# Copying the attention band into the score banks on ScalarE instead of multiplying it in on TensorE, with new instruction orders on all five engines

## The chip, the cores and the metric

The kernel runs on all 8 cores of one Trainium2 chip. Each core takes one of 8 batch entries (256 tokens of 128 features) and needs nothing from the others. The metric is the device time of the slowest core in microseconds. Before the change the median of three runs was 304.09 us (303.8 to 305.05).

## What is computed

A post-norm block of softmax attention, then six layers of windowed attention and a gated feed-forward, then another norm. Cut from the reference; what the change touches is `mask` in `local_attention`:

```python
def local_attention(q, k, v):           # 16 heads of 64, window w = 32
    ...                                 # each window of 32 queries sees its own and the previous 32 keys
    mask = (it < jb) | (it > jb + w) | (jb == -1)
    sim = jnp.einsum('bhwie,bhwje->bhwij', bq, bk2) * QK_SCALE
    sim = jnp.where(mask, -jnp.finfo(sim.dtype).max, sim)
    attn = jax.nn.softmax(sim, -1)
    ...
for i in range(DEPTH):                  # DEPTH = 6
    x = attn_layer(shift_tokens(x), Wqkv[i], q_scale[i], k_scale[i], Wo[i]) + x
    x = ffn_layer(shift_tokens(x), ln_g[i], ln_b[i], W1[i], b1[i], W2[i], b2[i]) + x
```

`attn_layer` projects q, k and v, norms q and k, multiplies them by rotary tables, runs the windowed attention and projects out; `ffn_layer` is a norm, two projections (one goes through GELU), their product, and a projection down.

## The kernel before

A core's 256 tokens are two tiles, t0 and t1, of 128 tokens on 128 partitions. Everything is fp32 but the mask. Each tile owns four banks of TensorE's output memory: psA and psB take the q and k projections, then the scores and later the weighted values of heads 0 to 7 (psA) and 8 to 15 (psB); psT takes transposes; psC takes the v projection, P transposes and everything of 128 columns. So in a row of order or profile a 0 or 1 behind a bank's name is the tile.

**Prologue.** The first attention block runs pair by pair of heads (L505 projections, L526 scores, L536 weighted values, L545 output). TensorE first spreads a bias row with two matmuls (L510) that wait for its load.

**One layer of one tile.** TensorE projects q and k in two halves (L619) and v in two halves (L628). ScalarE squares the projections (L851) and stores v (L844). VectorE multiplies by the tables out of the bank (L1078, L1080) and sums the squares (L1086); GpSimd adds (L465) and scales (L476). TensorE transposes (L634), ScalarE stores the transposes (L860, and L867 and L868 for k). **The mask**: `mask(l, t, h)`, L647, one bf16 matmul of 128x512, multiplies an identity by the band (0 where a key is seen, -1e30 where not) and starts the accumulation in the bank; `score` (L658, 16 small matmuls) adds onto it. VectorE takes maxima and shifts (L1102, L1108), ScalarE takes exp (L874), TensorE transposes the weights P, ScalarE stores them (L880), TensorE multiplies by V (L677). V first goes through 6 DMAs for t0 and 10 for t1 (L421, L410) that SyncE issues. Then come the norming of the context (L1126), its transposes, the output projection (L694), the residual (L1132), the norm (L597, L830, L1049, L601), the gain (L1137), up projections (L703), GELU (L898), product (L1144), down projection (L709) and next x (L1150). ScalarE changes its function table between the exp set and the GELU set (L760).

**What sets the order.** Every engine runs its instructions strictly in program order. That order comes from tables of numbers, one per kind of operation: `over_beats` counts beats, a layer starts every 8000, tile t1 `LAG` beats after t0, and where the beat equals a number of a table that operation is written for that layer, tile and half. Only the order of the numbers matters, not their distance. `stage(l)` picks the row of a table: 0 for the first layer, 2 for the last, 1 for those between. Before the change nearly all tables are `3 * (row,)`: all six layers have one order. Operations of t0 in a layer are interleaved with those of t1 in the same layer and, at the seam, with t1's end of the layer before.

`halve_consts` (L942, L943) makes the bf16 identity and band once, on VectorE in the prologue. `stay_busy` (L496) writes warm-up matmuls that nothing reads.

Of the kernel before, what the change touches and what calls it, by code (L numbers as in the profile page):

```python
# [15 lines left out]
BF16 = mybir.dt.bfloat16  # L16
# [5 lines left out]
PARTS = 128  # L22
# [46 lines left out]
LAG = 2524  # L69
FIRST_BEAT, END_BEAT = -864, 8889  # L70
PROJECT_QK = (
# [3 lines left out]
PROJECT_V = 3 * (((1296, 1848), (584, 1504)),)  # L75
TURN_QK = (
# [3 lines left out]
MASK = 3 * (((2536, 3056), (1784, 4384)),)  # L80
SCORE = 3 * (((3400, 4144), (3312, 4592)),)
SHIFT = (
    ((3456, 4184), (3632, 5024)),
    ((3456, 4184), (3632, 5016)),
    ((3456, 4184), (3632, 5016)))
TURN_P = 3 * (((4160, 4888), (4528, 5048)),)
PV = 3 * (((4496, 5656), (4880, 5376)),)
TURN_C = 3 * (((5648, 6024), (5056, 5880)),)
WO_AT = 3 * (((6200, 6248), (6216, 6368)),)
CENTRE = 3 * ((6680, 6664),)  # L90
TURN_XN = 3 * ((7296, 7136),)
UP = 3 * (((7408, 7520), (7800, 7808)),)
DOWN = 3 * ((7736, 7992),)
SQUARE = 3 * (((664, 688, 1392, 1648), (344, 360, 632, 1504)),)
STORE_V = (
    ((1592, 2112), (840, 2152)),
    ((1592, 2120), (840, 2152)),
    ((1592, 2112), (840, 2152)))
STORE_QK = 3 * (((2392, 3040, 3192, 3624), (2584, 3864, 4056, 4648)),)
EXP = 3 * (((3672, 5272), (4520, 5136)),)  # L100
STORE_P = (
    ((4704, 5960), (4944, 5608)),
    ((4680, 5960), (4944, 5608)),
    ((4704, 5992), (4944, 5608)))
STORE_C = 3 * (((6560, 6600), (5944, 6224)),)
SQUARE_DEV = 3 * ((7224, 6544),)
GELU = 3 * ((7952, 7144),)
ROTATE = (
# [1140 lines left out]
```

## Time and profile before

| | us |
|---|---|
| median of 3 runs | 304.09 |
| the profiled execution, as timed | 305.75 |
| its span on the slowest core (core 1), first to last instruction | 304.0 |
| spans of the 8 cores | 300.0 to 304.0 |
| prologue, up to the first L619 | 46.8 |
| first layer of t0, first L619 to first L619 of the next layer | 38.3 |
| a middle layer | 40.1 (one of them 41.7) |
| last layer up to t1's last weighted values (L677) | 39.2 |
| from there to the end | 17.6 |

The views are read so: a page gives the busy time of each engine; windows give busy time in stretches of the span, where the stretches here are cut at TensorE's first L619 of each layer; a timeline lists instructions in order, with the idle time in front of them and what ended it in brackets. An "x2" in a timeline row of fp32 matmuls often counts the passes of one written matmul.

### The profile page before, as it was taken

How to read it: one execution, taken by the hardware profiler on the slowest of the kernel's cores; microseconds unless marked ns; L12 is line 12 of the kernel's file. 1: busy time of each engine (PE TensorE's matmuls, PEld its weight loads, DVE VectorE, ACT ScalarE, POOL GpSimd, SP SyncE). 2: the span in 40 equal slices, each digit the busy share in tenths (PEclk: the TensorE clock that was granted, in tenths of full speed). 3: DMA queues.
4: the chain of work that ended last, by engine and by line, in shares of the span. 5: the costliest groups of instructions: out<-in, count | busy, mean ns of one | idle time of the engine just before them, and what ended most of it. 6: DMA issues, size and time to landing. Idle time of an engine off the chain costs nothing.

```text
span 304.0 us, 7504 instructions; the slowest of 8 cores (300.0 to 304.0 us)
## 1 busy us (share of the span) xinstructions
PE 275.4 (91%) x2796; PEld 191.0 (63%) x2796; DVE 226.0 (74%) x540; ACT 218.4 (72%) x529; POOL 132.9 (44%) x137
## 2 busy tenths in 40 slices
PE   6999997799899998999978999989999899998883
PEld 5655573368765586755766556866558675567672
DVE  3257737797779995799947889777999578996725
ACT  1579833986769875698945799676987569896454
POOL 9400084786016880158730368601678005873000
PEclk9999999999999999999999999999999999999999
DMA  5999400329401299007592034950164200722000
GB/s 137 305 298 278 145 0 2 93 64 187 110 3 47 61 197 216 6 2 176 112 243 67 0 97 130 205 166 0 26 171 114 80 2 1 192 61 66 2 0 17
DMA packets 17894, 31.00 MB, mean 102 GB/s; under 512 B 2881, under 2 KB 4673, under 8 KB 17858
## 3 DMA queue, kind: packets, MB, share of 16 engines
q1 hardware_dynamic: 17712, 30.48, 40.0%
q8 instruction: 22, 0.36, 0.5%
q14 instruction: 14, 0.11, 0.2%
q10 hardware_dynamic: 146, 0.04, 0.1%
HBM read 19.37 MB, written 0.13 MB: 64 GB/s over the span
## 4 chain that ended last, share of the span: by engine, by line
PE 75%; DVE 10%; ACT 9%; issue 4%; DMA 1%; DVEq 0%; ACTq 0%
PE psT L634 11%; PE psC L694 7%; PE psA L619 7%; PE psB L619 5%; PE psC L628 5%; PE psB L677 4%; PE psC L709 4%; PE psA L658 4%; PE psC L634 3%; PE psA L703 3%; PE psC L536 3%; PE psB L703 2%; ACT kT L868 2%; PE psA L677 2%; PE psB L658 2%
## 5 line engine op out<-in xcount | busy, mean ns | idle before, releaser
L465 POOL TENSOR_TENSOR arena<-arena 128x512 f32<-128x512 f32 x48 | 61.1, 1273 | 85.1 <-DVE arena L1080 84.6
L476 POOL TENSOR_TENSOR arena<-arena,rn 128x512 f32<-128x512 f32 x48 | 49.8, 1043 | 23.0 <-DVE rn L1097 21.6
L634 PE MATMUL psT<-ident,arena 128*128 128x128 f32 x288 | 42.8, 276 | 1.5 <-DVE arena L1126 1.0
L634 PEld LDWEIGHTS psT<-ident,arena 128*128 128x128 f32 x288 | 33.2, 141 | 14.9 <-issue 8.9
L760 ACT ACT_TABLE_LOAD x27 | 34.6, 1283 | 3.0 <-DVE arena L934 2.6
L868 ACT COPY kT<-psT 64x512 f32<-64x512 f32 x48 | 27.9, 580 | 8.6 <-PE psT L634 8.5
L1086 DVE TENSOR_REDUCE n<-arena 128x8 f32<-128x512 f32 x48 | 31.4, 675 | 0.3 <-ACT arena L851 0.3
L619 PE MATMUL psA<-wqkv,XS 128*128 128x512 f32 x48 | 25.7, 617 | 6.1 <-issue 3.2
L851 ACT ACTIVATE arena<-psA 128x512 f32<-128x512 f32 x24 | 14.2, 592 | 18.3 <-PE psA L619 17.5
L694 PE MATMUL psC<-arena,rest 128*128 128x128 f32 x192 | 24.7, 281 | 1.4 <-issue 1.4
L619 PE MATMUL psB<-wqkv,XS 128*128 128x512 f32 x48 | 25.2, 606 | 0.4 <-DVE arena L1080 0.4
L628 PE MATMUL psC<-wqkv,XS 128*128 128x512 f32 x48 | 24.6, 593 | 0.0
L694 PEld LDWEIGHTS psC<-arena,rest 128*128 128x128 f32 x192 | 23.3, 191 | 1.8 <-issue 1.5
L874 ACT ACTIVATE arena<-arena 128x512 f32<-128x512 f32 x24 | 15.2, 634 | 11.5 <-DVE arena L1108 11.4
L1078 DVE TENSOR_TENSOR arena<-psA,tables 128x512 f32<-128x512 f32 x24 | 16.5, 687 | 8.2 <-ACT arena L851 8.1
L461 POOL TENSOR_TENSOR tables<-rotary,scales 128x512 f32<-128x512 f32 x6 | 7.4, 1273 | 28.1 <-DVE Vs L968 28.1
L860 ACT COPY arena<-psT 128x512 f32<-128x512 f32 x24 | 14.1, 589 | 7.4 <-PE psT L634 7.4
L1114 DVE TENSOR_REDUCE sums<-arena 128x8 f32<-128x512 f32 x24 | 16.4, 684 | 2.5 <-ACT arena L874 2.3
L851 ACT ACTIVATE arena<-psB 128x512 f32<-128x512 f32 x24 | 14.3, 597 | 4.0 <-PE psB L619 3.3
L1078 DVE TENSOR_TENSOR arena<-psB,tables 128x512 f32<-128x512 f32 x24 | 16.5, 686 | 0.3
L1132 DVE TENSOR_TENSOR XR<-psC,XS 64x128 f32<-64x128 f32 x24 | 6.9, 289 | 12.7 <-PE psC L694 12.6
L1080 DVE TENSOR_TENSOR arena<-psA,tables 128x512 f32<-128x512 f32 x24 | 16.3, 680 | 0.0
(122 smaller groups left out, 601.8 us busy)
## 6 DMA issues: line engine op xcount, KB each, us to landing
wqkv<-wqkv_dram SPq DMA_DIRECT2D x36, 256.0 KB, 5.1
Vw<-arena SPq DMA_DIRECT2D x72, 128.0 KB, 2.4
rest<-rest_dram SPq DMA_DIRECT2D x12, 256.0 KB, 5.8
rest<-rest_dram SPq DMA_DIRECT2D x6, 341.0 KB, 3.7
Vw<-arena SPq DMA_DIRECT2D x24, 64.0 KB, 3.3
rest<-rest_dram SPq DMA_DIRECT2D x6, 192.0 KB, 4.8
scales<-scales_dram SPq DMA_DIRECT2D x1, 768.0 KB, 12.9
arena<-vw_dram SPq DMA_DIRECT2D x2, 256.0 KB, 7.0
```

The costliest lines, as they stand in the source:

```text
L465: nc.gpsimd.tensor_tensor(qs[t][j], qs[t][j], qc[t][j % 2], ALU.add).then_inc(added[t], 1)
L476: nc.gpsimd.tensor_tensor(heads(qs[t][j]), heads(qs[t][j]), rn[t][:, HALF_HEADS * j:HALF_HEADS * j + HALF_HEADS].unsqueeze(2) .to_broadcas ...
L619: nc.tensor.matmul(psAB[t][j % 2][:, :], XS[:, l, tokens(t)], wqkv[:, l % 2, at:at + HALF], start=True, stop=True).then_inc(proj_done[t], 1)
L628: nc.tensor.matmul(psC[t][:, :], XS[:, l, tokens(t)], wqkv[:, l % 2, at:at + HALF], start=True, stop=True).then_inc(projv_done[t], 1)
L634: mm = nc.tensor.transpose(bank[:, 128 * c:128 * c + 128], source[:, 128 * c:128 * c + 128], ident[:, :])
L658: mm = nc.tensor.matmul(looks(bank[WINDOW * i:WINDOW * i + WINDOW, 128 * c:128 * c + 128]), qT[t][:, HALF_PAIRS * h + c, WINDOW * i:WINDOW ...
L694: mm = nc.tensor.matmul(psC[t][:, 0:128], rest[:, l % 2, WO + DIM * c:WO + DIM * c + DIM], cT[t][:, c, :], start=c == 0, stop=c == PAIRS - 1)
L760: nc.scalar.preload_act_table_set(name)
L851: nc.scalar.activation(squares[t][j % 2], psAB[t][j % 2][:, :], ACT.Square).then_inc(squared[t], 1)
L868: last = nc.scalar.copy(kT[t][rows, chunks, a, front[t]:front[t] + PARTS], source[rows])
L1078: nc.vector.tensor_tensor(heads(qc[t][j % 2]), heads(bank[:, :]), cos.unsqueeze(1).to_broadcast([PARTS, HALF_HEADS, HEAD]), ALU.mult).then ...
L1086: nc.vector.tensor_reduce(n2[t][:, HALF_HEADS * j:HALF_HEADS * j + HALF_HEADS], heads(squares[t][j % 2]), AX.X, ALU.add).then_inc(summed[t ...
```

## The change

- `mask` moves from TensorE's program to ScalarE's: a `copy` of the fp32 band, broadcast over 8 heads, from SBUF into the 128x512 bank. It waits for the same semaphore as before (VectorE has read the projection out of the bank). The `score` matmuls are unchanged and add onto what the copy left. The score waits for the store of the k transposes, which ScalarE does after the copy.
- `halve_consts`, the bf16 identity and band and their semaphore go. ScalarE waits once for the constants' load.
- All order tables are new, `LAG` too (2524 to 2364), and now differ between the first layer, the middle ones and the last. The prologue's hand-written order changes on TensorE, ScalarE and VectorE. Counts of all other instructions stay, but ScalarE's table loads go from 27 to 25.

```diff
-LAG = 2524
-FIRST_BEAT, END_BEAT = -864, 8889
+LAG = 2364
+FIRST_BEAT, END_BEAT = -7920, 13809
...
-MASK = 3 * (((2536, 3056), (1784, 4384)),)
+MASK = (
+    ((744, 3272), (2512, 3408)),
+    ((1752, 2648), (2848, 4144)),
+    ((1728, 2920), (2176, 5152)))
...
-            def mask(l, t, h):
-
-                pe.wait_ge(sin_done[t], 4 * l + h + 3)
-                nc.tensor.matmul(psAB[t][h][:, :], ident_h[:, :], band_h[:, t].rearrange("p h k -> p (h k)"), start=True, stop=False, skip_group_check=True)
-
...
             pe.wait_ge(warm_cleared, 1)
             stay_busy(psT[0], WARM_START)
+            project1(0)
             spread_vb(0)
-            project1(0)
-            spread_vb(1)
             project1(1)
             score_pair1(0)
             values1(0)
             project1(2)
+            spread_vb(1)
+            values1(1)
             project1(3)
...
+            act.wait_ge(consts_in, 16 * 4)
+
...
+            def mask(l, t, h):
+
+                act.wait_ge(sin_done[t], 4 * l + h + 3)
+                nc.scalar.copy(looks(psAB[t][h][:, :]), band[:, t].unsqueeze(1).to_broadcast([PARTS, HALF_HEADS, LOOK]))
...
-            def halve_consts():
-                dve.wait_ge(consts_in, 16 * 4)
-                nc.vector.tensor_copy(ident_h[:, :], ident[:, :]).then_inc(halves_ready, 1)
-                nc.vector.tensor_copy(band_h[:], band[:].unsqueeze(2).to_broadcast([PARTS, TILES, HALF_HEADS, LOOK])).then_inc(halves_ready, 1)
```

**ScalarE, a middle layer.** This is the place where t0's k transposes are stored (`kT`) for its scores, while t1's projections are squared (L851 before, L938 after). Before:

```order
L891 ACTIVATE guess20<-guess0 128x16
L851 ACTIVATE arena<-psA1 128x512
L851 ACTIVATE arena<-psB1 128x512
L867 COPY kT1<-psT0 64x4x32
L868 COPY kT0<-psT0 64x4x128
L867 COPY kT1<-psT0 64x4x32
L868 COPY kT0<-psT0 64x4x128
L851 ACTIVATE arena<-psA1 128x512
L860 COPY arena<-psT0 128x512
L844 COPY arena<-psC1 128x4x2x64
```

After:

```order
L983 ACTIVATE guess20<-guess0 128x16
L943 COPY psA0<-band 128x512
L938 ACTIVATE arena<-psA1 128x512
L959 COPY kT1<-psT0 64x4x32
L960 COPY kT0<-psT0 64x4x128
L959 COPY kT1<-psT0 64x4x32
L960 COPY kT0<-psT0 64x4x128
L938 ACTIVATE arena<-psB1 128x512
L931 COPY arena<-psC1 128x4x2x64
L931 COPY arena<-psC0 128x4x2x64
L943 COPY psB0<-band 128x512
L952 COPY arena<-psT0 128x512
```

Both masks of t0 now stand in this run of copies, and the store of t0's second v half (`psC0`), which stood ahead of it, has moved into it.

**TensorE, start of the first layer.** L619 and L628 (after: L712 and L721) are the q/k and v projections. Before:

```order
L619 MATMUL psA0<-wqkv,XS 128x512
L619 MATMUL psB0<-wqkv,XS 128x512
L619 MATMUL psA0<-wqkv,XS 128x512
L628 MATMUL psC0<-wqkv,XS 128x512
L619 MATMUL psB0<-wqkv,XS 128x512
L628 MATMUL psC0<-wqkv,XS 128x512
L634 MATMUL psT0<-ident,arena 128x128 x4
L647 MATMUL psA0<-band_h,ident_h 128x512
L619 MATMUL psA1<-wqkv,XS 128x512
```

After:

```order
L712 MATMUL psA0<-wqkv,XS 128x512
L712 MATMUL psB0<-wqkv,XS 128x512
L712 MATMUL psA1<-wqkv,XS 128x512
L721 MATMUL psC1<-wqkv,XS 128x512
L721 MATMUL psC0<-wqkv,XS 128x512
L712 MATMUL psB1<-wqkv,XS 128x512
L712 MATMUL psA0<-wqkv,XS 128x512
L712 MATMUL psB0<-wqkv,XS 128x512
L727 MATMUL psT0<-ident,arena 128x128 x4
```

Three projections of t1 now stand ahead of the second half of t0's.

**TensorE, end of the last layer.** L677 (after: L765) is t1's last product with V, L709 (L797) t0's down projection, L694 (L782) the output projection, L597 (L690) the norm's first matmul. Before:

```order
L709 MATMUL psC0<-hid0,rest 128x128 x3
L677 MATMUL psB1<-Vw1,arena 32x128 x16
L634 MATMUL psT1<-ident,arena 128x128 x4
L694 MATMUL psC1<-arena,rest 128x128 x8
L597 MATMUL psC0<-centre,xg0 128x128
L597 MATMUL psC1<-centre,XR 128x128
```

After:

```order
L765 MATMUL psB1<-Vw1,arena 32x128 x16
L782 MATMUL psC0<-arena,rest 128x128 x4
L727 MATMUL psT1<-ident,arena 128x128 x4
L782 MATMUL psC1<-arena,rest 128x128 x4
L690 MATMUL psC0<-centre,XR 128x128
L782 MATMUL psC1<-arena,rest 128x128 x4
L690 MATMUL psC1<-centre,XR 128x128
```

Half of t0's output projection, its norm and its whole feed-forward have moved from ahead of t1's last product with V to behind it.

## Rows read from the trace of the kernel before

**Rows 1.** The page: busy time of each engine, and TensorE's granted clock in 40 slices.

```profile
PE 275.4 (91%) x2796; PEld 191.0 (63%) x2796; DVE 226.0 (74%) x540; ACT 218.4 (72%) x529; POOL 132.9 (44%) x137
PEclk9999999999999999999999999999999999999999
```

**Rows 2.** Windows by stage: us, busy of each engine, clock, DMA share, GB/s.

```profile
46.80:62.00 15.20, 11.58 (x38) 4.95 (x40) 11.30 (x23) 10.33 (x22) 8.99 (x10) 1.00 0.20 53
46.80:85.10 38.30, 33.20 (x382) 21.99 (x382) 29.54 (x65) 27.43 (x61) 19.16 (x20) 1.00 0.41 91
85.10:125.21 40.11, 37.89 (x424) 26.57 (x423) 33.01 (x76) 31.05 (x70) 19.19 (x20) 1.00 0.46 100
...
247.13:286.37 39.24, 36.82 (x392) 25.70 (x391) 32.10 (x73) 31.03 (x70) 19.20 (x20) 1.00 0.24 63
286.37:304.00 17.63, 10.29 (x102) 8.93 (x101) 8.06 (x28) 7.91 (x20) 0.00 (x0) 0.96 0.03 7
```

**Rows 3.** Groups by line, shapes apart: busy us, mean ns, idle before.

```profile
L874 ACT ACTIVATE arena<-arena 128x512 f32<-128x512 f32 x24 | 15.2, 634 | 11.5 <-DVE arena L1108 11.4
...
L860 ACT COPY arena<-psT 128x512 f32<-128x512 f32 x24 | 14.1, 589 | 7.4 <-PE psT L634 7.4
...
L647 PE MATMUL psA<-band_h,ident_h 128*128 128x512 bf16 x12 | 4.6, 380 | 0.0
```

**Rows 4.** TensorE's timeline in a middle layer: start us, duration, what.

```profile
139.72 0.38 PE L647 MATMUL psB<-band_h,ident_h 128*128 128x512 bf16 x1
139.94 1.02 PE L628 MATMUL psC<-wqkv,XS 128*128 128x512 f32 x2
...
147.47 0.38 PE L647 MATMUL psA<-band_h,ident_h 128*128 128x512 bf16 x1
147.96 1.08 PE L677 MATMUL psA<-Vw,arena 128*32 128x128 f32 x32
...
160.75 0.33 PE L601 MATMUL psC<-ident,xn 128*128 128x128 f32 x1 [0.80 <-DVE xn L1049]
...
178.16 0.38 PE L647 MATMUL psA<-band_h,ident_h 128*128 128x512 bf16 x1
179.18 1.10 PE L619 MATMUL psA<-wqkv,XS 128*128 128x512 f32 x2 [0.64 <-issue]
```

**Rows 5.** Windows in one middle layer, columns as in rows 2.

```profile
137.50:149.20 11.70, 11.59 (x132) 7.09 (x133) 10.93 (x23) 10.30 (x27) 9.17 (x11) 1.00 0.61 145
149.20:162.00 12.80, 10.35 (x176) 8.54 (x174) 8.28 (x21) 6.80 (x17) 4.49 (x4) 1.00 0.96 212
```

**Rows 6.** SyncE's timeline: the issue of t0's V relayout in a middle layer.

```profile
136.01 3.62 SPq L421 DMA_DIRECT2D Vw<-arena  x6
```

**Rows 7.** The page's DMA issues: KB each, median us to landing.

```profile
Vw<-arena SPq DMA_DIRECT2D x72, 128.0 KB, 2.4
```

**Rows 8.** TensorE's timeline, first layer: waits ahead of t0's second-half projections and later.

```profile
50.00 1.13 PE L619 MATMUL psA<-wqkv,XS 128*128 128x512 f32 x2 [1.25 <-DVE arena L1080]
...
60.47 1.12 PE L619 MATMUL psA<-wqkv,XS 128*128 128x512 f32 x2 [1.42 <-DVE arena L1080]
```

**Rows 9.** TensorE's timeline, end of the last layer.

```profile
286.37 1.08 PE L677 MATMUL psB<-Vw,arena 128*32 128x128 f32 x32
...
288.89 2.00 PE L694 MATMUL psC<-arena,rest 128*128 128x128 f32 x16
...
294.94 0.93 PE L703 MATMUL psA<-xg,rest 128*128 128x128 f32 x6 [0.28 <-DVE xg L1137]
...
296.98 1.00 PE L709 MATMUL psC<-hid,rest 128*128 128x128 f32 x6 [0.44 <-DVE hid L1144]
```

**Rows 10.** ScalarE's timeline in the tail: GELU of t1.

```profile
295.91 0.87 ACT L898 ACTIVATE gate<-psA,cols 128x128 f32<-128x128 f32 x3 [1.57 <-PE psA L703]
```

**Rows 11.** TensorE's timeline in the prologue: the bias row, then the first projection.

```profile
6.12 2.08 PE L510 MATMUL psA<-arena,warm 128*128 128x512 f32 x2 [1.73 <-DMA arena<-vb_dram]
7.99 1.60 PE L505 MATMUL psA<-arena 128*128 128x256 f32 x4
```

More of the change, by code:

```diff
@@ new lines @@
+TURN_QK = (
[3 rows of a table added]
+MASK = (
+    ((744, 3272), (2512, 3408)),
+    ((1752, 2648), (2848, 4144)),
+    ((1728, 2920), (2176, 5152)))
+SCORE = (
+    ((1760, 2816), (1352, 3832)),
+    ((1960, 2944), (1952, 3584)),
+    ((3728, 4632), (2912, 3976)))
+SHIFT = (
+    ((592, 2288), (1456, 3896)),
+    ((2880, 3560), (2792, 4392)),
+    ((4616, 5608), (3529, 3872)))
+TURN_P = (
+    ((2057, 3896), (3040, 4272)),
+    ((3080, 3600), (2960, 4440)),
+    ((4840, 5624), (3736, 5440)))
+PV = (
+    ((3656, 4144), (4008, 5160)),
+    ((3448, 4104), (3592, 5128)),
+    ((5144, 5856), (4752, 5664)))
@@ new lines @@
+TURN_C = (
+    ((3897, 5472), (4704, 5712)),
+    ((3896, 4592), (4984, 5720)),
+    ((5720, 7848), (5496, 5800)))
+WO_AT = (
+    ((5504, 5992), (5792, 6032)),
+    ((4792, 4848), (5752, 5832)),
+    ((6904, 8096), (5888, 7664)))
+CENTRE = (
+    (6272, 6280),
+    (5240, 6136),
+    (8968, 7856))
+TURN_XN = (
+    (6376, 6912),
+    (6224, 6752),
+    (10488, 8832))
+UP = (
+    ((6688, 7032), (7120, 7144)),
+    ((6328, 6408), (6792, 6848)),
+    ((10608, 11848), (9632, 9968)))
+DOWN = (
+    (7496, 7224),
+    (7384, 7200),
+    (13200, 12040))
@@ new lines @@
+SQUARE = (
[3 rows of a table added]
+STORE_V = (
+    ((-2496, 2192), (-6040, -1360)),
+    ((960, 2248), (-408, 1424)),
+    ((2224, 3496), (1736, 2920)))
+STORE_QK = (
[3 rows of a table added]
+EXP = (
+    ((4032, 5152), (3304, 4456)),
+    ((3712, 4976), (4224, 5152)),
+    ((5544, 7464), (6072, 6816)))
+STORE_P = (
+    ((4432, 5184), (4288, 4856)),
+    ((4304, 5424), (4992, 5240)),
+    ((6424, 8272), (6720, 6880)))
+STORE_C = (
+    ((5416, 6016), (5112, 5512)),
+    ((6024, 6504), (5248, 5872)),
+    ((8840, 9256), (6984, 7680)))
+SQUARE_DEV = (
+    (6792, 5944),
+    (6760, 6128),
+    (10048, 8040))
@@ new lines @@
+GELU = (
+    (6976, 6904),
+    (7592, 6824),
+    (11528, 9168))
+ROTATE = (
[3 rows of a table added]
+SUM_SQUARES = (
[3 rows of a table added]
+MAX = (
+    ((280, 2232), (1112, 2824)),
+    ((2696, 3552), (2760, 4104)),
+    ((4144, 5088), (3528, 3840)))
+SUM_WEIGHTS = (
+    ((2152, 3448), (1912, 4800)),
+    ((3616, 4736), (3072, 4800)),
+    ((4952, 6064), (3688, 4744)))
+RECIP = (
+    ((2448, 3632), (2440, 5336)),
+    ((4184, 4760), (3368, 5024)),
+    ((5488, 6648), (3800, 4800)))
+NORM_CTX = (
+    ((3384, 3912), (4496, 5408)),
+    ((4264, 5048), (4936, 5048)),
+    ((5720, 6880), (4672, 4872)))
@@ new lines @@
+RESID = (
+    (4688, 5960),
+    (5296, 5960),
+    (7288, 5872))
+NORMAL = (
+    (6672, 6768),
+    (6648, 6544),
+    (8624, 7600))
+GAIN = (
+    (6832, 6848),
+    (6960, 6608),
+    (9168, 8088))
+HIDDEN = (
+    (6904, 7312),
+    (7336, 7248),
+    (10544, 8600))
+OUT = (
+    (7232, 7608),
+    (7360, 7712),
+    (11224, 9208))
+ADD = (
[3 rows of a table added]
+SCALE_QK = (
[3 rows of a table added]
+LAST_CENTRE = 9424, 7272
+LAST_SQUARE_DEV = 4360, 3824
+LAST_NORMAL = 5824, 6624
+LAST_SUM = 3232, 1864
+GUARD = (
+    ((-7200, -1384), (-5016, 2376)),
+    ((-1448, -24), (408, 1585)),
+    ((-1384, 1048), (-88, 4992)))
@@ L147 @@
+LAST_DEV_STEPS = (4696, 5368, 5480), (4064, 5000, 6400)
 LAY_OUT_V = (
[L148 to L153 removed]
+    (1624, 6864),
+    (2712, 3480),
+    (2352, 8392))
+CROSS_V = (
+    (6392),
+    (576),
+    (-48))
+LOAD_REST = (304, 876, 1448, 2020)
+LOAD_WQKV = (2508, 3080, 3652, 4224, 4796, 5368)
 def constants():
@@ L909, in beat @@
                     square(l, t, SQUARE[c][t].index(s))
+                if s in MASK[c][t]:
+                    mask(l, t, MASK[c][t].index(s))
                 if s in STORE_QK[c][t]:
@@ L972, in _ @@
             store_v1(0)
+            recip1_head(0, 0)
             max_head1(0, 1)
```

150 lines of the change are left out of this document (50 added, 100 removed), and 39 rows, old and new, of tables (ADD, NORM_STEPS, PROJECT_QK, ROTATE).

## The prediction

> **What bounds the kernel now.** First the page: TensorE is busy 91% of the span, VectorE 74%, ScalarE 72%, GpSimd 44%, and TensorE's granted clock is full in all 40 slices [rows 1]. An average says little here, so next the windows by stage. In a middle layer of 40.11 us TensorE is busy 37.89 and ScalarE 31.05 [rows 2]: TensorE sets the pace, with some 2.2 us of waits, all in the chains of norm and feed-forward (0.80 and 0.64 us are two of them [rows 4]). At the ends it is otherwise. In the first 15.2 us of the first layer TensorE works 11.58 us, because only t0 has begun, and after t1's last product with V the remaining 17.63 us hold 10.29 us of it, warm-up matmuls among them [rows 2]. So there are two questions: what does TensorE gain in the middle layers by losing the masks and does ScalarE have room for them there, and what do the new orders do with the two ends. Last I read windows inside one middle layer. Where t0's scores meet t1's projections, TensorE is busy 11.59 of 11.70 us and ScalarE 10.30; in the 12.80 us behind it ScalarE works only 6.80 [rows 5]. ScalarE's room is behind that stretch, not in it.
>
> **What the change removes.** 24 mask matmuls, four in each layer. The row says 380 ns each [rows 3], but that is a matmul's length through the array; the next one starts 0.22 us behind it (139.72 to 139.94), and at a change of shape 0.49 us (147.47 to 147.96) [rows 4]. So a mask costs TensorE 0.22 us, at most 0.49: 24 x 0.22 = 5.3 us in all, 0.88 in a layer, of which not all is on the path. The one at 178.16 stands in front of a wait of 0.64 us for t1's next x [rows 4]: without it the wait starts earlier and ends when it did, so it is worth nothing. Making the bf16 constants costs VectorE two casts in the prologue, where TensorE is the one who is busy; I take nothing for them.
>
> **What it adds.** 24 copies of 128x512 fp32 from SBUF into a bank on ScalarE. The trace has no such direction. Nearest are bank to SBUF, 589 ns, and SBUF to SBUF, 634 ns [rows 3]. I take 0.59, as for the copy with one side in a bank, with 0.4 to 0.65 as bounds: 14.2 us in all, 2.36 in a layer. ScalarE then works 31.05 + 2.36 = 33.4 us of a layer, 84% of 40. As a total it fits. The Trainium skill (ScalarE: Activation LUTs, Step-by-step: what each stage is for) says that ScalarE reaches the accumulation banks with lower latency than SBUF; by that each copy would come out below the 634 ns of the SBUF row, which no row here can show for a write into a bank, and the sum would stand.
>
> **Where the copies stand in a middle layer.** By the order of the new kernel both masks of t0 stand in the full stretch, and t0's second v store has moved into it too, with its projection on TensorE. ScalarE's work there is then 10.30 + 2 x 0.59 + 0.59 = 12.1 us. TensorE's is 11.59, less two masks at 0.22, plus one projection of 0.86 (the 1.02 of 139.94 [rows 4], less the 0.16 by which a mask's 0.38 exceeds its 0.22): 12.0. Before, the same work would have been 11.70 + 0.86 = 12.56. If ScalarE runs without a hole, the stretch becomes 0.5 us shorter. If it keeps the holes that it has now (11.70 - 10.30 = 1.4), it takes 13.5 and the stretch is 0.9 longer. The scores wait for the k stores, which are queued behind the masks on ScalarE, and behind the scores come exp, transposes and the product with V. I take +0.1 for the stretch. The two masks of t1 fall into the 12.80 us where ScalarE is idle almost half of the time, and there TensorE gains 2 x 0.22 = 0.4. Together -0.3 us a layer, between -0.9 (all masks gained) and +0.7. Four middle layers: **-1.2 us** (-3.5 to +2.8).
>
> One queue deserves a look: SyncE's. The relayout of t0's V is issued from 136.01 for 3.62 us [rows 6] and lands 2.4 us later [rows 7], so at 142.0, and the first product with V starts at 147.96 [rows 4]: 5.9 us of slack. Its v store now comes some 5 us later in ScalarE's order (behind the table load, the norm's three small steps, a mask, four k copies and three squares or stores, where it stood ahead of all of these). The slack is nearly used up, not overdrawn; I cost it at nothing, and it belongs to what could make the stretch longer. The other new places of SyncE's loads move only weights, which have a layer of slack.
>
> **First layer.** Of 15.20 us TensorE waits 3.6, in four gaps of which 1.25 is the first and 1.42 the last [rows 2, 8]. Now three projections of t1 stand in the first gap. VectorE is busy 11.30 of these 15.2 us [rows 2], and GpSimd's tables are ready as before, so t0's own chain gets no shorter; what is gained is that t1 is further along when t0's scores begin. I move t1's two projections that stood behind the scores ahead of them: 1.7 us of TensorE work out of the full part, and 0.3 for the masks as in a middle layer. **-2.0 us**, between 0 (VectorE or ScalarE become the bound) and -4.5 (all gaps filled, all masks gained).
>
> **Last layer and tail.** From t1's last product with V to the last instruction it is now 17.63 us [rows 2]; order can't shorten this chain. But it starts at 286.37 [rows 9] because TensorE has done all of t0 first. The new order moves behind it half of t0's output projection (half of 2.00), two groups of up projections (0.93 - 0.16, say 0.7 each), the down projection (1.00 - 0.16) and two norm matmuls (0.2 each) [rows 4, 9]: 3.6 us. With 0.4 for masks, t1's last product comes 4.0 us earlier. The tail then holds two tiles: most of t0's work fits into its waits, but a GELU of 0.87 [rows 10], the product and the small norm steps come twice in one line. I count 1.5 us for them (0.9 for GELU, 0.6 for VectorE). **-2.5 us**, between 0 and -5 (the masks gained in full, the tail not longer). ScalarE's two table loads fewer are both in the tail, ahead of waits for TensorE; nothing for them.
>
> **Prologue.** TensorE's first real work waits for the bias row until 6.12 and the first projection starts at 7.99 [rows 11]. The projection goes first now, but behind its own loads, and TensorE is full from there on with the same work. **-0.2 us** (0 to -1.5).
>
> **Sum.** -1.2 - 2.0 - 2.5 - 0.2 = -5.9 us. The profiled execution has 304.0 us of span and 305.75 in all, so 1.75 lie around the span, which the change doesn't touch; it would become 299.85. The median of the runs is 1.66 below that execution: 304.09 - 5.9 = **298.2 us**.
>
> **Rivals.**
> (a) TensorE stays the only bound: all 24 masks are gained (-5.3), the gaps of the first layer are filled (-3.6), the tail brings 3.6 less 1.5, the prologue 0.5: 304.09 - 11.5 = 292.6. For it: 84% of ScalarE is room, and a new order may spread the holes. Against it: the stretch in which ScalarE is already busy 10.30 of 11.70.
> (b) ScalarE becomes the bound in that stretch: it keeps its holes, and each layer is 0.9 us longer; 6 x 0.9 = +5.4. The ends still bring, but in them the same stretch exists, say -1.5 each: 304.09 + 5.4 - 3.0 = 306.5. It decides as soon as the holes of 1.4 us remain and the ends bring less than 3.9 us together. For it: the late v store pushes the V relayout against the product with V.
> (c) The middle layers bring nothing and the ends little, because VectorE, with 11.30 of 15.20 us at the start, and the longer tail take it back: 1.0 us in all, 303.1.
>
> **How the numbers follow.** Forecast 0.57, (a) 0.2, (b) 0.11, (c) 0.12. A difference of 0.5%, 1.5 us, is about what a measurement of this kernel can tell from none. The range reaches from just below (a) to above (c) and leaves out (b): 291.5 to 304.5. Faster by over 0.5% are the forecast, (a) and a little of (c): 0.79; within 0.5%: 0.10; slower: 0.11.
>
> **What would show it.** In the profile after: a middle layer of 39.8 us between first projections; ScalarE at 33.4 us in it and close to full where t0's scores are made, TensorE waiting there for k stores for the first time; the band copies at 0.59 us; in the first layer TensorE's waits below 2 us in the first 15; the last product with V about 4 us earlier against the span's start of that layer and a tail of 19 instead of 17.6 us. It is wrong if the first product with V waits for DMA, if the copies take over 0.65 us, or if the middle layers change by more than 1 us either way. A lower granted clock, now 0.96 only in the tail [rows 2], would be a cause that none of the steps has.

## The result, and the profile after

The median of the four runs of the changed kernel is 308.2 us, against 304.13 of the kernel before. Some executions of any of these kernels fall in a slower state, with a lower granted clock on one die or both (here one, of 315.1 us), so every ratio below compares the other executions alone, while a median takes in all. The ratio is 1.0099, 95% interval 1.0058 to 1.014, and the three other runs are 305.98, 307.47 and 308.92 us. The change makes the kernel slower by 1%; forecast were 298.2 us, and the range ended at 304.5.

The profiled execution of the changed kernel took 305.98 us, 2.2 under that median and 1.5 under the middle one of those three, while that of before was 1.66 above its own. The two pages therefore stand closer together than the medians. The page of after, busy time and granted clock, the lines that answer to [rows 1]:

```profile
PE 274.4 (90%) x2772; PEld 189.1 (62%) x2772; DVE 227.9 (75%) x538; ACT 227.9 (75%) x551; POOL 132.1 (43%) x137
PEclk9999999899999999999999999999999999999999
```

TensorE is busy 1.0 us less, ScalarE 9.5 more. The 24 copies of 0.59 would make 14.2, but in the rows of run 7 below the next one starts 0.52 us behind a copy, which makes 12.5, and two of the table loads, of 1.28 each, are gone. The clock has a dent in slice 8, 53 to 61 us, which was not there before. The windows by stage of core 7, as [rows 2] (us, busy of PE, PEld, DVE, ACT, POOL, then clock, DMA share, GB/s):

```profile
44.30:59.50 15.20, 12.82 (x44) 5.66 (x48) 12.46 (x26) 12.49 (x28) 10.13 (x12) 0.95 0.00 1
44.30:85.29 40.99, 34.24 (x378) 22.69 (x378) 29.75 (x65) 29.78 (x65) 19.01 (x20) 0.96 0.36 85
85.29:125.70 40.41, 37.80 (x420) 26.06 (x419) 33.52 (x76) 32.84 (x74) 19.12 (x20) 1.00 0.42 113
...
166.91:208.45 41.54, 38.25 (x419) 26.24 (x419) 33.13 (x76) 32.96 (x74) 19.09 (x20) 1.00 0.40 110
...
249.10:284.27 35.17, 32.51 (x361) 21.88 (x365) 30.35 (x64) 29.17 (x65) 18.94 (x20) 1.00 0.21 54
284.27:304.20 19.93, 13.27 (x130) 12.10 (x130) 10.64 (x37) 9.12 (x27) 0.00 (x0) 0.99 0.03 7
```

The first layer is 40.99 us (38.30 before), the middle ones 40.4 to 41.5 (40.11), the last 35.17 (39.24), the tail 19.93 (17.63). One core is not enough here, because the stages now differ from core to core. So I read the same five stages from TensorE's timeline of all eight cores, in this and in every later run; the table gives the mean of the eight cores in us (the middle layers: mean of one, and lowest and highest of the 32).

| profiled execution | first L619 at | first layer | a middle layer | last layer | tail | last |
|---|---|---|---|---|---|---|
| before | 46.0 | 38.24 | 40.17 (40.10 to 41.69) | 39.30 | 17.55 | 301.8 |
| after | 44.1 | 39.82 | 40.95 (40.40 to 41.77) | 35.21 | 19.98 | 302.9 |
| difference | -1.9 | +1.6 | +3.1 for four | -4.1 | +2.4 | +1.1 |

So the ends bring 3.6 us together, and the five full layers take 4.7 (1.6 and 3.1). Where in a middle layer? First the same stretch as in [rows 5], from 10.46 us before to 1.24 us behind the start of t0's first product with V:

```profile
97.86:109.56 11.70, 11.05 (x130) 6.46 (x129) 10.90 (x23) 11.10 (x28) 9.38 (x10) 1.00 0.36 86
109.56:122.30 12.74, 11.37 (x185) 9.49 (x184) 9.53 (x23) 8.93 (x19) 3.49 (x4) 1.00 0.83 216
```

ScalarE works 11.10 of 11.70 us (10.30 before) and TensorE 11.05 (11.59): the two have changed places. TensorE's and then SyncE's timeline at the end of that stretch:

```profile
107.39 0.60 PE L727 MATMUL psT<-ident,arena 128*128 128x128 f32 x4
108.32 1.08 PE L765 MATMUL psA<-Vw,arena 128*32 128x128 f32 x32 [0.33 <-DMA Vw<-arena]
```

```profile
102.26 4.15 SPq L514 DMA_DIRECT2D Vw<-arena  x6
106.53 1.17 SPq L503 DMA_DIRECT2D Vw<-arena  x2
```

The six transfers that lay V out anew leave from 102.26 on, and the product with V waits for them. [Rows 6] and the 147.96 of [rows 4] gave them 12 us; now it is 6.1. In this core the wait is 0.33 us, and by itself it cost nothing: this layer is of the shortest kind (40.41), and where V is in time TensorE waits the same 0.33 us there for the store of P (core 0's last middle layer, 40.44). In the others it is up to 1.53 in the middle layers, for example in core 3, and 2.42 in its first layer, at t1's product, which then also runs at half clock:

```profile
77.62 1.94 PE L765 MATMUL psA<-Vw,arena 128*32 128x128 f32 x32 [2.42 <-DMA Vw<-arena]
108.01 1.08 PE L765 MATMUL psA<-Vw,arena 128*32 128x128 f32 x32 [0.79 <-DMA Vw<-arena]
190.39 1.08 PE L765 MATMUL psA<-Vw,arena 128*32 128x128 f32 x32 [1.53 <-DMA Vw<-arena]
```

The chain of work that ended last, in the stretch around that product (start, length, what), shows the same from the other side. Before, no DMA of this kind stood in it. First core 7, then core 3 at the product that waited 1.53 us:

```profile
104.94 0.85 SPq L514
105.84 2.35 DMA Vw<-arena
108.32 1.08 PE psA L765 x32
```

```profile
186.16 4.19 DMA Vw<-arena
190.39 1.08 PE psA L765 x32
```

The transfer on which the product hangs took 2.35 us in one core and 4.19 in the other. In all, 18 of the 32 middle layers have such a wait, 2.0 us in a core on the mean. Less the 0.33 that is waited there in any case, that is 1.3 of the 3.1 us. Another 1.2 is what four layers of the shortest kind cost (40.41 against 40.11); which wait makes those 0.3 us a layer was not found.

The first layer answers to [rows 8]:

```profile
54.55 0.60 PE L727 MATMUL psT<-ident,arena 128*128 128x128 f32 x4
57.45 1.60 PE L712 MATMUL psB<-wqkv,XS 128*128 128x512 f32 x2 [2.30 <-DVE arena L1168]
58.98 1.93 PE L746 MATMUL psA<-kT,arena 128*32 128x128 f32 x32
```

The gaps of 1.25 and 1.42 us are one of 2.30 now, and behind it the granted clock is at the lower of its two levels, 1.2 GHz: the score matmuls take 1.93 us where 1.08 is usual. From 54 to 62 us the mean granted clock is 0.79 to 0.89 in five of eight cores and 1.00 in all eight before. The copies themselves are as expected, in the view of one tile (min/median/max ns):

```profile
L943 ACT COPY psA<-band x12: 581/582/612, 55.6 to 268.4; 128x512 f32<-128x512 f32 x12
L943 ACT COPY psB<-band x12: 581/611/628, 60.2 to 275.6; 128x512 f32<-128x512 f32 x12
```

The end answers to [rows 9, 10]: t1's last product with V (284.20), what now stands behind it, and the two GELUs that follow each other.

```profile
284.20 1.08 PE L765 MATMUL psB<-Vw,arena 128*32 128x128 f32 x32
285.21 1.16 PE L782 MATMUL psC<-arena,rest 128*128 128x128 f32 x8
```

```profile
293.68 0.88 ACT L990 ACTIVATE gate<-psA,cols 128x128 f32<-128x128 f32 x3 [0.87 <-PE psA L791]
295.45 0.88 ACT L990 ACTIVATE gate<-psA,cols 128x128 f32<-128x128 f32 x3 [0.90 <-PE psA L791]
```

And the prologue answers to [rows 11]: the projection comes first, and the bias row is there by the time it is wanted.

```profile
4.22 2.05 PE L598 MATMUL psA<-arena 128*128 128x256 f32 x4
6.06 1.38 PE L603 MATMUL psA<-arena,warm 128*128 128x512 f32 x2
```

### The profile page after: what moved, and what is told of

Read it like the earlier page. It is cut to its first block, busy times and chain, and to the rows that moved or that the text cites. A ratio compares the mean times of both kernels' runs of the same rounds, so it can differ in the third digit from the quotient of the medians.

```text
span 304.2 us, 7476 instructions; the slowest of 8 cores (301.4 to 304.2 us)
## 1 busy us (share of the span) xinstructions
PE 274.4 (90%) x2772; PEld 189.1 (62%) x2772; DVE 227.9 (75%) x538; ACT 227.9 (75%) x551; POOL 132.1 (43%) x137
## 4 chain that ended last, share of the span: by engine, by line
PE 57%; ACT 21%; DVE 12%; issue 5%; SPq 2%; DMA 2%; DVEq 0%; ACTq 0%
PE psT L727 8%; PE psC L782 7%; ACT kT L960 5%; PE psB L765 4%; PE psA L791 4%; ACT arena L938 3%; PE psA L712 3%; PE psA L746 3%; PE psC L797 3%; PE psC L629 3%; PE psC L727 3%; PE psB L791 3%; PE psT L589 2%; SPq L514 2%; ACT arena L931 2%
## 5 line engine op out<-in xcount | busy, mean ns | idle before, releaser
L727 PE MATMUL psT<-ident,arena 128*128 128x128 f32 x288 | 43.4, 278 | 1.6 <-ACT arena L952 0.7
L564 POOL TENSOR_SCALAR n<-n 128x16 f32<-128x16 f32 x24 | 5.9, 244 | 68.0 <-DVE n L1174 67.6
L712 PE MATMUL psB<-wqkv,XS 128*128 128x512 f32 x48 | 25.6, 617 | 2.3 <-DVE arena L1168 2.3
L712 PE MATMUL psA<-wqkv,XS 128*128 128x512 f32 x48 | 25.5, 612 | 1.4 <-issue 1.3
L938 ACT ACTIVATE arena<-psA 128x512 f32<-128x512 f32 x24 | 14.3, 595 | 15.2 <-PE psA L712 15.1
L782 PE MATMUL psC<-arena,rest 128*128 128x128 f32 x192 | 25.0, 281 | 0.0
L721 PE MATMUL psC<-wqkv,XS 128*128 128x512 f32 x48 | 24.1, 593 | 0.0
L782 PEld LDWEIGHTS psC<-arena,rest 128*128 128x128 f32 x192 | 23.3, 191 | 0.8 <-issue 0.4
L1166 DVE TENSOR_TENSOR arena<-psA,tables 128x512 f32<-128x512 f32 x24 | 16.5, 688 | 8.9 <-ACT arena L938 8.7
L952 ACT COPY arena<-psT 128x512 f32<-128x512 f32 x24 | 14.2, 592 | 7.8 <-PE psT L727 7.3
L1166 DVE TENSOR_TENSOR arena<-psB,tables 128x512 f32<-128x512 f32 x24 | 16.3, 681 | 0.3
L972 ACT COPY arena<-psC 128x512 f32<-128x512 f32 x24 | 14.0, 582 | 3.4 <-PE psC L727 3.3
L1168 DVE TENSOR_TENSOR arena<-psB,tables 128x512 f32<-128x512 f32 x24 | 16.4, 682 | 0.0
```

The costliest lines, as they stand in the source:

```text
L712: nc.tensor.matmul(psAB[t][j % 2][:, :], XS[:, l, tokens(t)], wqkv[:, l % 2, at:at + HALF], start=True, stop=True).then_inc(proj_done[t], 1)
L721: nc.tensor.matmul(psC[t][:, :], XS[:, l, tokens(t)], wqkv[:, l % 2, at:at + HALF], start=True, stop=True).then_inc(projv_done[t], 1)
L727: mm = nc.tensor.transpose(bank[:, 128 * c:128 * c + 128], source[:, 128 * c:128 * c + 128], ident[:, :])
L782: mm = nc.tensor.matmul(psC[t][:, 0:128], rest[:, l % 2, WO + DIM * c:WO + DIM * c + DIM], cT[t][:, c, :], start=c == 0, stop=c == PAIRS - 1)
L938: nc.scalar.activation(squares[t][j % 2], psAB[t][j % 2][:, :], ACT.Square).then_inc(squared[t], 1)
L1166: nc.vector.tensor_tensor(heads(qc[t][j % 2]), heads(bank[:, :]), cos.unsqueeze(1).to_broadcast([PARTS, HALF_HEADS, HEAD]), ALU.mult).then ...
```

## The experiments

The theory: (1) a mask on ScalarE costs more than it frees, because it stands ahead of stores that TensorE waits for; (2) in the new orders the late store of V makes the product with V wait for its transfer; (3) the first layer loses by the clock. The rival: the new orders lose by themselves and the masks are harmless. Ratios are to the kernel before on the same chip, with 95% intervals.

**1. The old order with all masks on ScalarE.** The kernel before, `mask` called in ScalarE's program at its old beats, the bf16 constants gone.

```diff
-                nc.tensor.matmul(psAB[t][h][:, :], ident_h[:, :], band_h[:, t].rearrange("p h k -> p (h k)"), start=True, stop=False, skip_group_check=True)
+                nc.scalar.copy(looks(psAB[t][h][:, :]), band[:, t].unsqueeze(1).to_broadcast([PARTS, HALF_HEADS, LOOK]))
```

> The kernel before with one thing changed: the mask is the ScalarE copy, at the same beats of the old tables. Theory 1 (the copies themselves cost, because two of them stand in a stretch in which ScalarE was busy 10.30 of 11.70 us): a middle layer grows from 40.1 to about 40.8 us and the time is 306 to 309. Theory 2 (the copies are harmless and the new orders cost): TensorE gains 3 x 0.22 us a layer, a middle layer takes 39.5 and the time is 300 to 301.5.

311.85 us, ratio 1.0174 (1.0121 to 1.0227). Most middle layers take 40.66, the mean is 40.86. The first layer grows as well, from 38.24 to 40.38 on the mean. The masks alone, in an order not made for them, lose half a microsecond or more a layer and 2.1 us in the first. In none of its cores does a product with V wait for a DMA.

**2. The new orders with the masks on TensorE,** directly ahead of the scores.

> The changed kernel with its new orders, but the mask is the TensorE matmul again, put directly ahead of its scores. Theory 1 (the copies cost): ScalarE loses 14.4 us of work, a middle layer falls from 40.4 to 41.5 to below 40.1, and the time is 301 to 303. Theory 2 (the orders cost): 24 x 0.22 = 5.3 us come back onto TensorE and the time is 308 to 312.

One run alone can be compared, 307.09 us, so there is no ratio. By stages: first layer 40.34 on the mean (37.88 to 42.65), middle layers 40.60 at the least and 40.75 on the mean, last layer 35.9, tail 20.0. The new orders are slower than the old one in the middle without any mask on ScalarE, and the product with V waits for its transfer in all eight cores here too, in the fourth layer for 0.45 to 0.99 us. With the masks on ScalarE the best layer is 40.40, the mean 40.95. So in these orders the masks on ScalarE give the best layer 0.2 us and cost 0.2 on the mean: of the 3.1 us that the middle layers lost, 2.3 stand without them, by this one execution.

**3. The old kernel with the new prologue.** Only the order written by hand in the prologue is new.

> The kernel before with only the prologue's hand-written order of the changed kernel on TensorE, ScalarE and VectorE. Theory 1 (the prologue alone brings what the trace shows, the first q projection at 43.6 to 45.7 instead of 44.5 to 47.0 us after the start of a core): 2.0 to 2.8 us less, 301.3 to 302.1, the rest unchanged. Rival (cores differ by over 2 us in that moment in both traces, so it is the landing of the loads and no gain of the order): within 0.5 us of before.

304.14 us, ratio 0.9968 (0.9929 to 1.0006); first L619 at 44.4 us on the mean of the cores, all else as before. The span of the median core, on the mean of the runs, is 1.2 us shorter than that of before on the same chip (300.05 to 301.29). The prologue is worth 1.2, not 0.2, and not the 2.0 to 2.8 that I expected of this run; the ratio by itself isn't clear of 1.

**4. The changed kernel with idle matmuls in the gap of the first layer.**

```diff
+                if (l, t) == (0, 1) and s == PROJECT_QK[c][t][3]:
+                    stay_busy(psT[1], 8)
```

> The changed kernel plus 8 warm-up matmuls (1.8 us of TensorE) in the 2.3 us gap of the first layer, after which its clock was granted at half for 3.3 us. Theory A (the clock fell because of that gap, and the scores behind it are on the path): the clock stays full there and the first layer of t0 shrinks by 1.2 to 1.8 us, the time by 1.0 to 1.8. Theory B (ScalarE or VectorE set the first layer's pace there): the clock stays full but the time changes by less than 0.4 us.

310.74 us, ratio 1.0097 (1.0052 to 1.0141): nothing gained. The clock is at 1.00 from 54 to 62 us in all eight cores, so the gap was what lowered it there. But the first layer is still 38.9 to 43.4 us, 40.7 on the mean: TensorE reaches the product with V earlier and waits for the transfer instead, in core 1 for 1.80 us and then at a low clock:

```profile
66.18 1.80 PE L765 MATMUL psA<-Vw,arena 128*32 128x128 f32 x32 [1.80 <-DMA Vw<-arena]
```

**5. The changed kernel with t0's second store of V earlier,** and **6. the same with the idle matmuls.**

```diff
-    ((-2496, 2192), (-6040, -1360)),
-    ((960, 2248), (-408, 1424)),
+    ((-2496, 1003), (-6040, -1360)),
+    ((960, 1745), (-408, 1424)),
```

> The changed kernel with the second store of V of tile t0 moved ahead on ScalarE, by its beat, in the first and the middle layers (nothing else). Theory A (the late store of V eats the slack of the transfer that lays V out anew, and TensorE then waits for it): the waits of the first product with V for that transfer, 1.4 to 4.5 us in a core between 85 and 250 us, fall under 0.5 us; middle layers 40.4 in nearly all cores instead of 40.4 to 41.8; the time 1 to 2.5 us below the changed kernel's (some 304 to 306.5). Theory B (the waits come of the transfer itself, by chance of the queue, or the store that went ahead pushes the stores of k back): middle layers stay at 40.9 to 41.5 or more and the time at 307 to 309.

> The same, with the 8 idle matmuls ahead of t1's fourth q and k projection of the first layer. Theory A: with V early the matmuls that keep TensorE busy now show their whole worth: first layer 38.2 to 38.9 with the clock at 1.00 up to 85 us, the time another 0.5 to 1 us below the run without them (303 to 305.5). Theory B: the wait for V takes the place of the lost clock again, as in the run with the late store (first layer 38.9 to 43.4), no gain.

Run 5: 306.83 us, 1.0062 (1.0039 to 1.0086). No product with V waits for DMA any more, in none of the eight cores, but the middle layers are not 40.4: they are 40.55 to 41.18, 40.82 on the mean, and nearly alike in all cores. The time from t1's first projections to t0's first scores grew from 3.22 to 3.69 us (medians of 32). Moved ahead, the store of V pushes the k stores back. Both theories had half of it right: the wait for DMA came of the late store, and at the places tried ScalarE can't do the store for nothing. The first layer is 41.0 on the mean (39.2 to 43.1), longer than the 39.8 of the changed kernel, with the clock down again. Run 6: 305.54 us, 1.0011 (0.9992 to 1.0031). With V early the idle matmuls show their worth: first layer 38.46 to 38.67 in all eight cores (two of them still wait for t1's V, 0.52 and 1.16 us). In the last layer, whose order is that of the changed kernel, seven cores now wait 1.2 to 1.9 us for V, and it takes 35.9 for 35.2. The changed kernel's loss of 1% is gone; what is left is a kernel as fast as before.

**7. The old order with t1's two masks on ScalarE, 8. with t0's two, and 10. with t1's second alone.** The edit of run 1, under a condition on the tile and the half.

> The kernel before with only t1's two masks of each layer as copies of ScalarE, at their old beats; t0's masks stay on TensorE. Theory A (ScalarE bounds the stretch in which t0's scores are made and not the other one): middle layers 39.9 to 40.1, the time within 0.5 of before. Theory B (four or two copies cost the same wherever they lie, since ScalarE is 72% busy and each pushes its stores): half of the loss seen with all four, middle layers 40.4, the time 1.5 to 3 us above before.

> The kernel before with only t0's two masks of each layer as copies of ScalarE, at their old beats. Theory A: it has the whole loss of the run with all four: middle layers 40.6 to 40.7, the time 3 to 6 us above before, with the wait for the store of P (0.75 us) ahead of the product with V. Theory B: half of it, middle layers 40.4.

> The kernel before with only t1's second mask (heads 8 to 15) as a copy of ScalarE, at its old beat; t1's first mask stays on TensorE, so against the run with both of t1's it tells which of the two cost the 0.36 us a layer. Theory A (a copy costs by what is queued behind it: the first stood ahead of the store of P that the product with V waits for, the second stands in an idle stretch of ScalarE): middle layers 40.1, ratio 1.00, TensorE's wait ahead of the product with V back at 0.33 us. Theory B (each copy costs a share, some 0.2): middle layers 40.3, the time 1 us above before.

| masks on ScalarE | middle layer, us | first layer, mean | ratio |
|---|---|---|---|
| none (before) | 40.11 | 38.24 | 1 |
| t1's two (7) | 40.47 (+0.36) | 38.76 | 1.0071 (1.0046 to 1.0097) |
| t0's two (8) | 40.31 (+0.20) | 40.42 | 1.0082 (1.0066 to 1.0098) |
| t1's second (10) | 40.11 (0.00) | 38.46 | 1.001 (0.999 to 1.0029) |
| all four (1) | 40.66 (+0.55) | 40.38 | 1.0174 (1.0121 to 1.0227) |

The middle layer is the usual one of the 32. Theory A of runs 7 and 8 fell: I had t1's masks in ScalarE's idle stretch, and they cost more in a middle layer than t0's. That of run 10 held. The pieces add up (0.36 and 0.20 to 0.55), which fits costs that lie one behind the other. t0's masks lose most of their time elsewhere, in the first layer. Run 7, ScalarE and then TensorE at the place where they lie, core 2:

```profile
145.28 0.59 ACT L858 COPY psA<-band 128x512 f32<-128x512 f32 x1
145.80 0.59 ACT L846 COPY arena<-psC 128x512 f32<-128x512 f32 x1
146.28 0.60 ACT L887 COPY arena<-psC 128x512 f32<-128x512 f32 x1
```

```profile
147.02 1.08 PE L677 MATMUL psA<-Vw,arena 128*32 128x128 f32 x32 [0.75 <-ACT arena L887]
```

The kernel before, TensorE in the same core:

```profile
146.00 1.08 PE L677 MATMUL psA<-Vw,arena 128*32 128x128 f32 x32 [0.33 <-ACT arena L880]
```

Two copies ahead of the store of P (L887) is now the mask of t1's first half. TensorE waits 0.42 us longer for that store. The mask matmul that it lost had stood in this very wait (its record is missing in this core; in [rows 4] it is there, at 147.47, ahead of the product at 147.96), so it had cost nothing. t1's second mask stands where ScalarE has a hole, and run 10 shows what a copy costs there: its layers are 40.11, and ScalarE's wait behind it is 0.64 instead of 1.16 us.

```profile
151.78 0.61 ACT L858 COPY psB<-band 128x512 f32<-128x512 f32 x1
152.30 0.64 ACT L881 ACTIVATE arena<-arena 128x512 f32<-128x512 f32 x1
153.58 1.17 ACT L875 COPY kT<-psT 64x512 f32<-64x512 f32 x2 [0.64 <-PE psT L634]
```

It costs nothing and it brings nothing: TensorE, rid of that mask, now waits 0.18 us for the store of k ahead of the same scores.

What t0's copies do shows in run 8. The first stands on ScalarE ahead of the squares of t1's first projection, and VectorE waits for these before it multiplies out of the bank and so frees it. VectorE in core 2 of before, then ScalarE and VectorE in core 2 of run 8:

```profile
97.24 0.69 DVE L1078 TENSOR_TENSOR arena<-psA,tables 128x512 f32<-128x512 f32 x1 [0.32 <-ACT arena L851]
```

```profile
98.20 0.58 ACT L858 COPY psA<-band 128x512 f32<-128x512 f32 x1
98.72 0.58 ACT L853 ACTIVATE arena<-psA 128x512 f32<-128x512 f32 x1
```

```profile
99.40 0.69 DVE L1087 TENSOR_TENSOR arena<-psA,tables 128x512 f32<-128x512 f32 x1 [0.54 <-ACT arena L853]
```

TensorE's next projection into that bank starts 3.40 us behind t1's first, for 3.30 before, though a mask matmul between them is gone. The wait for t1's next x, in front of which t0's other mask matmul stood, is 0.85 for 0.64. In the first layer the same place is the gap of 1.42 us of [rows 8], and it grows past 2.3; behind it the clock falls in seven of the eight cores, as here in core 0:

```profile
60.91 2.08 PE L619 MATMUL psA<-wqkv,XS 128*128 128x512 f32 x2 [2.37 <-DVE arena L1089]
```

So either half of the change loses the clock there alone: it fell behind a gap of 2.3 to 2.4 us, which the copies make in the old order, and which the new orders make without the copies (run 2, where it fell in five of the eight cores).

**11. The old order with t0's second store of V late,** masks on TensorE, one number changed.

```diff
-    ((1592, 2120), (840, 2152)),
+    ((1592, 3100), (840, 2152)),
```

> The kernel before, masks on TensorE, with one number changed: in the middle layers t0's second store of V stands on ScalarE behind the first pair of k stores (some 3.5 us later), about where the changed kernel has it. Theory A (the late store alone makes TensorE wait for the transfer that lays V out): the product with V of t0 waits for DMA, 0.3 to 1.8 us a layer, unlike in each core and layer; middle layers 40.2 to 41.5; the time 1 to 4 above before. Theory B (the slack of 5.9 us holds it): no such wait, middle layers 40.1, the time as before, and the waits seen in the changed kernel need its other orders.

Theory A holds. 308.85 us, ratio 1.0148 (1.0121 to 1.0175): this one number costs about as much as the whole change. Middle layers 40.17 to 43.05, mean 40.80. Core 1, TensorE and SyncE:

```profile
108.54 1.08 PE L677 MATMUL psA<-Vw,arena 128*32 128x128 f32 x32 [1.14 <-DMA Vw<-arena]
...
162.06 1.39 PE L677 MATMUL psA<-Vw,arena 128*32 128x128 f32 x32 [1.10 <-DMA Vw<-arena]
```

```profile
101.68 5.04 SPq L421 DMA_DIRECT2D Vw<-arena  x6
```

The second line is t1's product, whose transfers stand in SyncE's queue behind t0's and the weights'. In the long layer the lateness of t0's V went on to t1's.

**9. The old middle with the new ends, 12. the last layer set by hand, 13. the same with idle matmuls.** Run 9 is the kernel before with the new prologue; in the last layer t0's end, from the second half of its output projection on, stands behind t1's last product with V, as in the changed kernel. Run 12 leaves t0's output projection and residual at their old places, puts its norm's first matmul into a wait of TensorE and its up projections ahead of t1's. The numbers of t0 in the tables' rows for the last layer, of before, of run 9 and of run 12 (its other steps alike):

```diff
-before: WO_AT (6200, 6248)   RESID 6304   CENTRE 6680   SQUARE_DEV 7224   TURN_XN 7296   UP (7408, 7520)
+run 9:  WO_AT (6200, 13096)  RESID 12288  CENTRE 13968  SQUARE_DEV 15048  TURN_XN 15488  UP (15608, 16848)
+run 12: WO_AT (6200, 6248)   RESID 6304   CENTRE 7410   SQUARE_DEV 8140   TURN_XN 15030  UP (15221, 15222)
```

Run 13 adds `stay_busy(psT[0], n)` with n = 4, 3 and 4 in the three waits around t1's last product with V.

> The kernel before, masks on TensorE, with two parts of the change alone: the new order of the prologue, and in the last layer the end of t0 (second half of the output projection, norm, feed-forward, last norm) behind t1's last product with V, in the order of the changed kernel. All other orders are the old ones. Theory A (the two ends are what the new orders are worth, and they add up): last layer 35 to 35.5 us instead of 39.2, tail 19.9 instead of 17.6, first projection at 43.4 to 44.6, middle layers 40.11; the time 1.5 to 2.7 below before, ratio 0.990 to 0.995, and 0.7 to 1.7 below the run with the new prologue alone. Theory B (the shorter last layer of the changed kernel came of the masks on ScalarE or of all its orders together): last layer not under 36, so with the longer tail no gain over the new prologue alone.

> The run with the old middle and the new ends, with its last layer set by hand: in that run core 5 lost its full clock in the 2.1 us of waits ahead of t1's last product with V (1.94 us long instead of 1.08, tail 21.0 instead of 19.9). Here t0's output projection and residual stand at their old places again, its norm's first matmul fills the wait of 1.41 us, its norm steps run behind t1's last exp and its up projections ahead of t1's. Theory A (what of t0 stood in the tail was on the chain there, and the clock fell by the empty wait): t1's last product with V stays where it was, the tail shrinks from 19.9 to 18.4 to 19.4 us, spans of undisturbed cores 297.5 to 298.5, the time 301.5 to 303.3, ratio to before 0.988 to 0.997 and clearly below 1. Theory B (the chain of t1 and the two GELUs set the tail whatever stands beside them): tail 19.9, no gain over that run, ratio 0.996 to 1.000.

> The run with the last layer set by hand, with 4, 3 and 4 idle matmuls (0.22 us each) in TensorE's three waits around t1's last product with V (0.99, 0.69 and 0.97 us in a core at full clock). Theory A (the lower granted clock in two of that run's eight cores, 1.93 us for that product and a tail of 21.4 and 21.6 us, comes of these waits): granted clock 1.00 in all cores from 279 to 290 us, tail 18.9 to 19.1 in all eight, the time 300.8 to 302.8, ratio to before 0.985 to 0.992. Theory B (the clock falls for another reason): one to four cores still show 0.5 there and tails over 21, no gain over 0.9933.

| run | last layer | tail | sum | us, median | ratio |
|---|---|---|---|---|---|
| before | 39.30 | 17.55 | 56.85 | | 1 |
| after | 35.21 | 19.98 | 55.19 | 308.2 | 1.0099 |
| 9 | 36.90 | 20.07 | 56.97 | 303.79 | 0.9984 (0.9964 to 1.0003) |
| 12 | 37.63 | 19.56 (18.9 to 21.6) | 57.19 | 303.31 | 0.9933 (0.9906 to 0.996) |
| 13 | 37.62 | 18.90 (all) | 56.52 | 303.31 | 0.9954 (0.9931 to 0.9977) |

Theory A of run 9 fell: moving t0's end behind t1's product takes 2.4 us out of the last layer and puts 2.5 into the tail. That run is not told from the one with the new prologue alone. The 1.7 us that the changed kernel gains here need its order of the whole last layer, the first half included, and in part its masks on ScalarE: with them on TensorE (run 2) the sum is 55.9. Which part of the order does it was not tried. Run 12 is faster than before clear of noise, by 0.7%, with a tail of 18.9 in six cores, but two of its cores had tails of 21.3 and 21.6 us. Core 1 of run 12, windows with the clock in the third place from the end:

```profile
281.00:283.00 2.00, 2.00 (x36) 1.78 (x36) 0.00 (x0) 1.10 (x5) 0.00 (x0) 0.63 0.04 8
283.00:285.00 2.00, 1.04 (x11) 0.68 (x4) 1.38 (x5) 0.00 (x0) 0.00 (x0) 0.50 0.00 0
```

Filled with idle matmuls these waits cost nothing, and all eight cores have 18.9: the waits were the cause of the lost clock. The sum is then 0.3 us under before, and with 1.2 of the prologue that is 1.5 us, the 0.5% of the ratio. I had expected 0.985 to 0.992. The intervals of 12 and 13, taken on two chips, overlap, so it isn't settled whether the idle matmuls help the slowest core over many runs. Either is faster than both kernels of this study.

## Why the prediction was wrong

- **Middle layers, -1.2 us forecast, +3.1 measured** (mean of the cores). This is the step that failed. It took "+0.1 for the stretch" and a gain of 0.4 for t1's masks. The copies were sized well: 0.58 to 0.61 us for 0.59 forecast, ScalarE at 32.8 to 33.1 us in a layer for 33.4. What was wrong was to price a copy by the room on ScalarE and a mask matmul by its 0.22 us on TensorE. Runs 7, 8 and 10 show the price by place: 0.36, 0.20 and 0 us a layer for a copy or pair, by what is queued behind it. And three of a layer's four mask matmuls were free on TensorE, because a wait stood at or behind each; what the fourth gave back, the copy ahead of the squares took (run 8). The prediction saw that of the one ahead of the wait of 0.64 us; t1's two it counted at 0.4 us, and runs 7 and 10 show a gain from neither. The 0.49 us of [rows 4] from the mask at 147.47 to the product it read as a change of shape; it was a wait for P, with the mask inside. It also looked for both gains in the second window of [rows 5], where the copies do stand in the new order, while the matmul at 147.47 lies in the first. These are prices in the old order. In the new one, by run 2, the masks on ScalarE are 0.2 us a layer of the 0.8 lost; the rest came with the orders, for which +0.1 for the stretch was far too little.
- **The V relayout, "nearly used up, not overdrawn; I cost it at nothing".** It was overdrawn. More than half of the middle layers wait 0.3 to 1.5 us for V, different in each core, and run 11 shows that such a late store alone costs up to 3 us in a layer. The issue began 5.9 us later against the product, where the prediction had some 5. The median landing time of [rows 7] was taken as if it were fixed, and the issue of 3.62 us too: the issue was 4.15 and 5.04 us in the rows above, the landing 2.35 and 4.19. The test that the prediction set itself, that the first product with V must not wait for DMA, is the one that failed.
- **First layer, -2.0 forecast, +1.6 measured.** The early work of t1 did come (TensorE busy 12.82 of the first 15.20 us, 11.58 before). Behind it a gap of 2.30 us and the wait for V, at half clock, took it back. Without both (run 6) the layer is 38.5, still not under the old 38.24: with the masks on ScalarE the work brought forward gained nothing. In run 2, with the masks on TensorE, the shortest of the cores had 37.88 at full clock, a wait of 0.98 us for V included, so the order may be worth something without the copies; one core doesn't settle it.
- **Last layer and tail, -2.5 forecast, -1.7 measured.** t1's last product 4.1 us earlier (4.0 forecast), the tail 2.4 longer (1.5 forecast). The mechanism held, the size of the tail was off.
- **Prologue, -0.2 forecast, -1.2 by run 3** (-1.9 between the two profiled executions). Right in sign, mis-sized: the wait of 1.73 us of [rows 11] goes, for which the text took almost nothing.
- **The rivals.** (b), ScalarE as the bound of the stretch with the V relayout pushed against the product, came nearest, with +0.9 us a layer for 0.8 measured and 306.5 in all. It got 0.11. It named the V relayout, but its 0.9 was worked out from holes of 1.4 us kept on ScalarE, and 0.6 was left of them; its first layer gained where the real one lost. That the sizes agree is in part luck. The rule named beside the copies (the Trainium skill, ScalarE: Activation LUTs, Step-by-step: what each stage is for) agrees with the trace only loosely: the copies into a bank have medians of 0.58 and 0.61 us, the copy out of one 0.59, and the 0.63 between two places in SBUF is an exp and no copy. It changed nothing.

With +3.1 and +1.6 in place of -1.2 and -2.0 and the other terms as they were, the sum is 304.09 + 3.1 + 1.6 - 2.5 - 0.2 = 306.1. These two terms make most of the error. They are means of the cores; the time is that of the slowest. That the uneven waits for V and the clock weigh more there would explain the rest; it was not measured apart.

## What to carry to other kernels

An operation moved to another engine costs there by what is queued behind it, not by the engine's idle share: read the rows around the place where it will stand, and ask of each store behind it who waits for it. On the engine that it leaves, it is worth nothing if it stood in front of a wait. And a transfer's slack is spent core by core: a median of 2.4 us and a slack of a few tenths meant waits in every core here, and the metric is the slowest core. Last, look at the gaps that a change makes longer: behind one of 2.3 us the clock fell as well.

## What the runs showed of the hardware

- The issue of the same six small transfers by SyncE took 3.62, 4.15 and 5.04 us in three places, and the landing of one 2.35 and 4.19 us in two. In the changed kernel the product of the second layer waited 0.33 us for them in one core and 1.10 in another.
- TensorE's granted clock fell to its lower level behind a wait of 2.30 us in the first layer, in five of eight cores, and in two of eight behind waits of 0.99 and 0.69 us with 0.6 us of work between them in the last. A few idle matmuls in those waits kept it at 1.00 behind them, in all eight cores of the profiled executions with them.
- A copy of 128x512 fp32 by ScalarE from SBUF into a bank takes 581 to 628 ns, like one out of it, and the accumulating score matmuls add onto what it left there.
